# Column sums for attention, token lists sorted on TensorE, rows gathered per tile, f32 expert weights in the first expert pass, bf16 tables written in the delta stage

### Which function is being tuned?

```python
# attention: the softmax runs over an axis of length 1, so it is all ones,
# and every query gets the sum of v over the sequence
attention = jax.nn.softmax(attn_logits, axis=1)
values = jnp.einsum('bhqk,bhkd->bhqd', attention, v)
return jnp.einsum('bsf,of->bso', values, w_o)
...
# expert layer (ffn), run twice, 8 experts, top 2
logits = xm @ Wg
probs = jax.nn.softmax(logits, axis=-1)
topk_p, topk_i = jax.lax.top_k(probs, TOP_K)
order = jnp.argsort(topk_i.reshape(-1))
tok_idx = order // TOP_K
xs = xm[tok_idx]
for e in range(E):
    h = jax.nn.relu(xs @ W1[e] + b1[e])
    ye = h @ W2[e] + b2[e]
    m = (e_sorted == e)[:, None].astype(xs.dtype)
    y = y + m * ye
y = y * p_sorted[:, None]
out = zeros.at[tok_idx].add(y)
```

### Which lines change?

- Attention: PE multiplies the normalized tiles by a column of ones, so that wv and wo see one vector each. Right after, x is normalized again and the router's logits are made in the same stage; x goes to `x1_d`, its normalized rows in bf16 to `xn_d`.
- `ffn`: instead of scattering the rows, 32 matmuls of one-hot matrices give for each of the 39 tiles the list of its tokens and their probabilities. Each tile's rows are gathered from `xn_d` by an indirect DMA (five buffers), and its results, scaled by the probability, are scattered: in the first pass to `y_d`, in the second one by an accumulating DMA straight to `out`, each waiting for the one before. b2 enters by a matmul. Weights come in halves. The combine stage at the end is gone.
- The first pass gathers f32 weights with a casting DMA (the first set is loaded in the attention stage); the bf16 tables for the second pass are written in 64 casts of 1 MB during the delta stage.
- Delta stage: GpSimd adds the two result rows of `y_d` to x per tile; the diagonal matrices of the convolution are made during the first expert pass; a fifth pipeline step `gate` normalizes the output for the second pass and makes its logits (22 iterations instead of 21). The weights of the delta stage are cast from f32 straight to on-chip memory at the end of the first pass.

```diff
 @block.tensor  (attention)
-                for c in range(8):
-                    for n in range(2):
-                        i = pe.matmul(bk[n][:, :], xfA[:, (t * 8 + c) * 128:(t * 8 + c + 1) * 128],
-                                      wvT_s[:, c * D + n * 512:c * D + (n + 1) * 512],
-                                      start=(c == 0), stop=(c == 7))
+            for t in range(NT):
+                pe.wait_ge(S["xn1"], t + 1)
                 for c in range(8):
+                    i = pe.matmul(ub[c], xn1[t % 3][:, c * 128:(c + 1) * 128], ones_bf[:, 0:1],
+                                  start=(t == 0), stop=(t == NT - 1))
 ...
 @block.tensor  ffn
+                pe.wait_ge(S["rsb"], g + 1)
+                for s in range(2 * NT):
+                    i = pe.matmul(pb[3][:, 0:195], sA[:, 128 * s:128 * (s + 1)], sB[:, 195 * s:195 * (s + 1)],
+                                  start=(s == 0), stop=(s == 2 * NT - 1))
 ...
 @block.gpsimd  (start)
-            for i in range(8):
-                pool.dma_start(out=w1bfd[128 * i:128 * (i + 1), :],
-                               in_=w1r_d[128 * i:128 * (i + 1), :]).then_inc(S["wc1"], 16)
-            for i in range(8):
-                pool.dma_start(out=w2bfd[128 * i:128 * (i + 1), :],
-                               in_=w2r_d[128 * i:128 * (i + 1), :]).then_inc(S["wc2"], 16)
+            pool.dma_start(out=cols(wv_a), in_=rows(wvT)).then_inc(S["lwv"], 16)
+            pool.dma_start(out=cols(wo_a), in_=rows(woT)).then_inc(S["lwo"], 16)
+            pool.dma_start(out=w1p[0][0], in_=w1f_d[0][0:128, :]).then_inc(S["pfA"], 16)
+            pool.dma_start(out=w1p[0][1], in_=w1f_d[1][0:128, :]).then_inc(S["pfA"], 16)
+            pool.dma_start(out=w2p[0][0], in_=w2f_d[0][0:128, :]).then_inc(S["pfA"], 16)
 @block.gpsimd  ffn
+                t1, t2 = (w1f_d, w2f_d) if g == 0 else (w1h_d, w2h_d)
+                def weights(k, layer, piece):
+                    s, j = stream(k), tile_of(k)
+                    dst = (w1p if layer == 1 else w2p)[s][piece]
+                    pool.indirect_dma_start(
+                        out=dst, out_offset=None, in_=(t1 if layer == 1 else t2)[piece],
+                        in_offset=IndirectOffsetOnAxis(ap=widx[:, j:j + 1], axis=0),
+                        bounds_check=bc_w, oob_is_err=False).then_inc(S[f"gw{layer}{'AB'[s]}{piece}"], 16)
+                def tokens(k):
+                    j = tile_of(k)
+                    pool.indirect_dma_start(
+                        out=xin[k % NX], out_offset=None, in_=xn_d,
+                        in_offset=IndirectOffsetOnAxis(ap=xidx[:, j:j + 1], axis=0)).then_inc(S[f"xg{k % NX}"], 16)
+                def scatter(k):
+                    j = tile_of(k)
+                    off = IndirectOffsetOnAxis(ap=yidx[:, j:j + 1], axis=0)
+                    if g == 0:
+                        pool.indirect_dma_start(out=y_d, out_offset=off, in_=ysb[k % NY], in_offset=None,
+                                                bounds_check=bc_y, oob_is_err=False).then_inc(S[f"ys{k % NY}"], 16)
+                    else:
+                        if k > 0:
+                            pool.wait_ge(S[f"ys{(k - 1) % NY}"], 16 * ring(NY, k - 1, g))
+                        pool.indirect_dma_start(out=out, out_offset=off, in_=ysb[k % NY], in_offset=None,
+                                                compute_op=ALU.add).then_inc(S[f"ys{k % NY}"], 16)
+                for k in range(NTI + 1):
+                    n = NTI * g + k
+                    if k < NTI:
+                        nx = after(k)
+                        pool.wait_ge(S["hmm"], 4 * n + 2)
+                        if nx < NTI:
+                            weights(nx, 1, 0)
+                        elif g == 0 and stream(k) == 0:
+                            pool.dma_start(out=cols(wk_s), in_=rows(wkT)).then_inc(S["cwk"], 16)
+                        pool.wait_ge(S["hmm"], 4 * n + 4)
+                        if nx < NTI:
+                            weights(nx, 1, 1)
 ...
+                        if k + NX < NTI:
+                            tokens(k + NX)
+                    if k > 0:
+                        nx = after(k - 1)
+                        pool.wait_ge(S["ymm"], 2 * n - 1)
+                        if nx < NTI:
+                            weights(nx, 2, 0)
 ...
+                        scatter(k - 1)
-                for t in range(NT):
-                    for s in range(2):
-                        pool.indirect_dma_start(
-                            out=xs_d, out_offset=IndirectOffsetOnAxis(ap=posu[:, s * NT + t:s * NT + t + 1], axis=0),
-                            in_=xall[:, t * D:(t + 1) * D], in_offset=None).then_inc(S["xsc"], 16)
 @block.gpsimd  delta stage
+            def combine(u):
+                pool.wait_ge(S["cld"], 16 * (u + 1))
+                pool.wait_ge(S["cy0"], 16 * (u + 1))
+                pool.wait_ge(S["cy1"], 16 * (u + 1))
+                pool.tensor_tensor(rtile[:, :], rtile[:, :], ND[:, :], ALU.add).then_inc(S["csx"], 1)
+                pool.wait_ge(S["csx"], u + 1)
+                pool.tensor_tensor(rtile[:, :], rtile[:, :], DP[:, :], ALU.add).then_inc(S["cx2"], 1)
+                    if i in range(16) and s in (0, 4, 6, 10):
+                        src, dst, r = CASTS[4 * i + (0, 4, 6, 10).index(s)]
+                        pool.dma_start(out=dst[r:r + 64, :], in_=src[r:r + 64, :]).then_inc(S["wc"], 16)
+                    if tl is not None and tl + 1 < NT and s == 13:
+                        combine(tl + 1)
 @block.tensor  delta stage
+            def gate(s, t):
+                if s == 6:
+                    pe.wait_ge(S["cgx"], t + 1)
+                    pe.wait_ge(S["tr"], TU["h", t] - 1)
+                    for c in range(8):
+                        i = pe.transpose(pbt[:, 128 * c:128 * (c + 1)], x3n[:, 128 * c:128 * (c + 1)], id_bf[:, :])
+                    i.then_inc(S["tw"], 1)
```

More of the change, by code:

```diff
@@ L27 @@
 BIGV = 1.0e9
+NX = 5
+NY = 4
+NB = 4
+GC = 895
+RND = 12582912.0
+SEED = 1597463007.0
+POOL_T = (3, 7, 11, 15)
 class Tick:
@@ new lines, in build_nc @@
+        hT = [mix[:, (7 + 2 * i) * D:(9 + 2 * i) * D] for i in range(2)]
+        ysb = [mix[:, (11 + 2 * i) * D:(13 + 2 * i) * D].bitcast(F32) for i in range(NY)]
+        wv_a, wo_a = mix[:, 0:8 * D], mix[:, 8 * D:16 * D]
+        abc = mix[:, 7 * D:9 * D].bitcast(F32)
+        zer = mix[:, 17 * D:19 * D].bitcast(F32)
+        xn1 = [wA[:, (29 + i) * D:(30 + i) * D] for i in range(3)]
+        sA = mix[:, 7 * D:11 * D]
+        sB = mix[:, 11 * D:11 * D + 6240]
+        sE = mix[:, 11 * D + 6240:11 * D + 7488]
@@ L271, in build_nc @@
         u6 = lambda n, t: 7 * t + O6[n] + 1
+        CASTS = [(src, dst, 64 * r) for r in range(16) for src, dst in
+                 ((w1f_d[0], w1h_d[0]), (w1f_d[1], w1h_d[1]), (w2f_d[0], w2h_d[0]), (w2f_d[1], w2h_d[1]))]
         names = (
[L275 to L283, removed]
@@ new lines, in _ @@
+            sp.wait_ge(S["x1s"], 16 * NT)
+            sp.wait_ge(S["oz"], 16)
+            barrier(sp, 1)
+            sp.dma_start(out=ccon[:, :], in_=ccon_d).then_inc(S["cco"], 16)
+            sp.dma_start(out=rtile[:, :], in_=x1_d[0:128, :]).then_inc(S["cld"], 16)
+            sp.dma_start(out=ND[:, :], in_=y_d[0:128, :]).then_inc(S["cy0"], 16)
+            sp.dma_start(out=DP[:, :], in_=y_d[T:T + 128, :]).then_inc(S["cy1"], 16)
+            for i in ITERS:
+                tl, fb, tp, ts, tg = stage(i)
+                if tl is not None:
+                    sp.wait_ge(S["cx2"], tl + 1)
+                    sp.dma_start(out=x2_d[128 * tl:128 * (tl + 1), :], in_=rtile[:, :]).then_inc(S["cx2s"], 16)
+                if tg is not None:
+                    sp.wait_ge(S["cgx"], tg + 1)
+                    sp.dma_start(out=xn_d[128 * tg:128 * (tg + 1), :], in_=x3n[:, :]).then_inc(S["cxs"], 16)
+                if ts is not None:
+                    if ts > 0:
+                        sp.wait_ge(S["cso"], 16 * ts)
+                    sp.wait_ge(S["cx2s"], 16 * (ts + 1))
+                    sp.dma_start(out=rr[:, :], in_=x2_d[128 * ts:128 * (ts + 1), :]).then_inc(S["crr"], 16)
+                if tl is not None and tl + 1 < NT:
+                    u = tl + 1
+                    if tp is not None:
+                        sp.wait_ge(S["b6w"], u6("Z3", tp))
+                    else:
+                        sp.wait_ge(S["cx2"], u)
+                    sp.dma_start(out=ND[:, :], in_=y_d[128 * u:128 * (u + 1), :]).then_inc(S["cy0"], 16)
+                    sp.dma_start(out=DP[:, :], in_=y_d[T + 128 * u:T + 128 * (u + 1), :]).then_inc(S["cy1"], 16)
+                    sp.wait_ge(S["cxl"], u)
+                    sp.wait_ge(S["cx2s"], 16 * u)
+                    sp.dma_start(out=rtile[:, :], in_=x1_d[128 * u:128 * (u + 1), :]).then_inc(S["cld"], 16)
+                if i == 18:
+                    sp.wait_ge(S["tw"], TU["v", NT - 1])
```

(111 more changed lines are left out.)

1008 lines of the change are left out of this document (439 added, 569 removed).

### Where does the old version spend its time?

One profiled execution on the slowest core, in us unless ns is written; L12 is line 12 of the kernel. 1 busy time (PEld: TensorE's weight loads), 2 busy tenths in 40 slices (PEclk: granted clock), 3 DMA queues, 4 the chain that ended last, 5 costly groups with the idle time before them and its releaser, 6 DMA issues.

```text
span 3325.6 us, 54141 instructions; the slowest of 8 cores (3262.9 to 3325.6 us)
## 1 busy us (share of the span) xinstructions
PE 2068.3 (62%) x20816; PEld 1564.9 (47%) x20816; DVE 986.6 (30%) x2315; ACT 718.8 (22%) x1850; POOL 627.6 (19%) x848
## 2 busy tenths in 40 slices
PE   0370000022489999970199999999744299999970
PEld 0120000020357776750088888888622267767750
DVE  1412000033112222212445555555435022222214
ACT  1300000030011211110144554544413012211110
POOL 1000000004112222103322233232213112112204
PEclk9995555555799999985599999999955699999995
DMA  9999999999841112369600111100034741141269
GB/s 193 115 115 115 114 116 113 113 159 242 307 159 55 59 59 100 108 201 294 175 27 25 35 40 40 40 20 27 27 121 152 266 147 62 59 150 59 75 225 303
DMA packets 104427, 399.99 MB, mean 120 GB/s; under 512 B 33553, under 2 KB 34786, under 8 KB 99058
## 3 DMA queue, kind: packets, MB, share of 16 engines
q0 software_dynamic: 51520, 231.47, 35.8%
q1 hardware_dynamic: 52658, 165.06, 14.5%
HBM read 928.50 MB, written 185.34 MB: 335 GB/s over the span
## 4 chain that ended last, share of the span: by engine, by line
PE 52%; another core or an unknown queue 20%; DMA 12%; DVE 5%; ACT 3%; issue 3%; SPq 2%; POOL 2%; DVEq 0%; ACTq 0%; POOLq 0%
PE pb L516 16%; PE pb L500 15%; DMA w1A<-ys_d,posu 4%; PE pb L751 4%; PE pb L552 4%; DMA xall<-xs_d 4%; PE pb L770 2%; PE pbt L733 2%; SPq L327 1%; PE pbt L482 1%; PE pb L666 1%; DMA xs_d<-xall,posu 1%; DMA ioc_s<-ioc 1%; PE pb L653 1%
## 5 line engine op out<-in xcount | busy, mean ns | idle before, releaser
L442 PE MATMUL pbt<-id_bf,xall 128*128 128x128 bf16 x256 | 32.4, 306 | 515.1 <-ACT xall L853 514.8
L516 PE MATMUL pb<-w2A,xall 128*128 128x512 bf16 x1280 | 297.2, 393 | 9.4 <-DMA w2A<-w2bfd,widx 8.3
L1249 DVE TENSOR_SCALAR xall<-pb,b1c 128x128 bf16<-128x128 f32 x624 | 175.9, 344 | 419.8 <-PE pb L500 419.7
L500 PEld LDWEIGHTS pb<-xall,w1A 128*128 128x128 bf16 x5120 | 292.8, 98 | 11.7 <-issue 2.7
L500 PE MATMUL pb<-xall,w1A 128*128 128x128 bf16 x5120 | 296.1, 221 | 2.3 <-DVE xall L1228 2.3
L885 ACT ACTIVATE xall<-pb,b1c 128x128 bf16<-128x128 f32 x624 | 178.0, 368 | 499.3 <-PE pb L500 499.3
L500 PEld LDWEIGHTS pb<-xall,res 128*128 128x128 bf16 x4864 | 274.6, 98 | 12.3 <-issue 3.8
L500 PE MATMUL pb<-xall,res 128*128 128x128 bf16 x4864 | 277.8, 219 | 3.5 <-DVE xall L1228 3.5
L516 PE MATMUL pb<-res,xall 128*128 128x512 bf16 x1216 | 270.7, 381 | 0.0
L442 PEld LDWEIGHTS pbt<-id_bf,xall 128*128 128x128 bf16 x256 | 24.7, 137 | 518.3 <-issue 518.2
L1502 POOL DMA_INDIRECT b1c<-b1r,bidx x78 | 78.2, 1003 | 714.0 <-PE pb L500 497.6
(11 more groups left out here) (272 smaller groups left out, 3598.5 us busy)
## 6 DMA issues: line engine op xcount, KB each, us to landing
ys_d<-xall SPq DMA_DIRECT2D x78, 512.0 KB, 3.2
w1bfd<-w1r POOLq DMA_DIRECT2D x8, 4096.0 KB, 180.0
w2bfd<-w2r POOLq DMA_DIRECT2D x8, 4096.0 KB, 491.3
x_d<-res SPq DMA_DIRECT2D x48, 512.0 KB, 30.0
xall<-xs_d SPq DMA_DIRECT2D x78, 256.0 KB, 3.7
res<-x_d SPq DMA_DIRECT2D x4, 4096.0 KB, 22.6
xs_d<-zero SPq DMA_DIRECT2D x1, 9984.0 KB, 645.8
res<-x SPq DMA_DIRECT2D x1, 8192.0 KB, 51.6
```

The costliest lines, as they stand in the source:

```text
L442: i = pe.transpose(pts[t % 2][:, c * 128:(c + 1) * 128], xall[:, t * D + c * 128:t * D + (c + 1) * 128], id_bf[:, :])
L500: i = pe.matmul(pb[q][:, cc * 128:(cc + 1) * 128], w1[:, c * HF + (4 * q + cc) * 128:c * HF + (4 * q + cc + 1) * 128], xT[k % 2][:, c * 12 ...
L516: i = pe.matmul(pb[4 + m][:, :], hT[k % 2][:, c * 128:(c + 1) * 128], w2[:, c * D + m * 512:c * D + (m + 1) * 512], start=(c == 0), stop=( ...
L1249: i = v.tensor_scalar(hT[k % 2][:, m * 128:(m + 1) * 128], pb[q][:, cc * 128:(cc + 1) * 128], b1c[k % 4][:, m:m + 1], 0.0, ALU.add, ALU.max)
```

### How fast was the old version?

| | before |
|---|---|
| time, median of 3 | 3334.87 us |
| profiled execution, span of its slowest core | 3325.6 us |
| spans of the 8 cores | 3262.9 to 3325.6 us |
| mean granted TensorE clock, dies 0 and 1 | 0.824, 0.827 |
| PE busy | 2068.3 us (62%) |
| DVE / ACT / POOL busy | 986.6 / 718.8 / 627.6 us |
| software DMA queue (q0) | 231.47 MB, 35.8% of 16 engines' span |
| hardware DMA queue (q1) | 165.06 MB, 14.5% |

### Did it help?

Faster: a run takes 21.9% less time than it did.

The changed kernel takes 0.7806 of the time of the kernel before, with a 95% interval of 0.7759 to 0.7854. Its five times lie between 2593.65 and 2711.53 us; the three near 2705 us are of executions in which one die ran at a lower granted clock, and the comparison leaves them out, so that 2593.65 and 2598.84 us are the two that count. The profiled execution took 2598.84 us, and its slowest core, core 3, spans 2597.1 us.

A forecast was written before the change was run, and what follows sets the result against it. Full DMA engines casting expert tables bound the time until 702 us; the expert loops and delta stage were PE-bound. Terms 185 + 740 + 45 + 870 + 60 + 620 + 15 = 2535 us; forecast 2540 us, range 2430 to 2690 us.

The forecast's parts named there:

- main cause: Front: the expert table casts leave it, so it takes 185 us instead of 878.
- The rival: Front, follow-up runs only: the wait for the zero fill, not the casts, made it long; no chance given.
- The front: Stretch up to the first expert matmul: estimated at 185 us instead of 878 once the table casts leave.
- the list of what remains in the front: Front: x, column sums, two weight loads of 18.8 us each, a second normalization and the router, 185 us.
- The first pass: First expert loop: casting gathers beside tokens and results do not hide wholly, 740 us instead of 614.
- about eight such loads: First expert loop: casting gathers of 8.4 MB for each new expert, together 525 to 600 us.
- The duration of a load: First expert loop: one casting gather of 8.4 MB takes 66 us at 128 GB/s, or 75 us.
- The gap and delta stage: Between the expert loops: gap shrinks from 165 to 45 us, delta stage grows from 804 to 870 us.
- fit, but slow its small loads: Delta stage: 67 MB of casts, about 525 us of DMA, fit at a DMA share of 0.09; 870 us with added work.
- Second routing, second pass and tail: From second routing to the end: 176 us become 60, second loop 594 grows to 620, last combine 95 becomes 15.
- The feared chain of accumulating scatters: Second loop: 39 serial scatters of 35 us make it 1365 us, whole about 3410 with slower delta; slower overall: 0.02.

### Why was the prediction right, and where its terms were off?

The forecast was 2540 us with a range of 2430 to 2690 us, and the changed kernel takes 2594 to 2599 us. The direction and the main cause held. The sum of the stages came out 62 us short on the slowest core, core 3 (2535 against 2597), by misses that partly cancelled; on core 0, from whose trace the forecast was read, it came out 57 us short.

**The main cause held: the casts of the expert tables, 67 MB written, leave the front.** The forecast said that the DMA engines bound the first 702 us while PE worked 91 us. With the casts put back into the attention stage, and all else changed, the first expert matmul moved from 246 to 824 us and the kernel took 3033.6 us instead of 2597.1: 436 of the 728 us that the profiled spans differ by hang on where the casts stand. The rival, the hold of the zero fill on the stage's end, was taken away from the kernel before: the attention stage then ended at 285 us, and still the first expert matmul came at 887 us, since GpSimd waited for the last cast until 711 us. That stage's arithmetic was the old one and was done by 285 us, so it did not make the long front either.

The other 292 us are read from the stages of the run with the casts in front, against the kernel before. Its second routing has 102 us less (74 us against 176), as no row scatter stands there, and its second pass with the tail has 73 us less (616 against 689), as no combine follows. The gap with the delta stage has 62 us less (907 against 969), the front 54 us (824 against 878), the first pass 1 us. These parts were not tried one by one; the 54 us hold the column sums, the zero fill and the row scatter, among others.

**The front was forecast at 185 us and took 246 us on the slowest core, 193 on core 0.** The step that failed is the list of what remains in the front: it names the two weight loads of the attention and none of the experts' first weights. The changed kernel loads expert 0's weights ahead of the routing; three cores started their experts at 193 to 200 us and five at 238 to 247 us. Without that load all eight started at 216 to 223 us. On the five the load is thrown away, and the tokens of the first tile stand in one queue behind a second casting gather: 58 us of wait on core 3, from 186 to 244 us. The bytes show it: core 3 moved 18.1 MB from 180 to 288 us, two sets of weights (W1 and W2 of one expert in bf16, 8.4 MB) and the tokens of five tiles, and core 7, one of the three, 10.0 MB from 180 to 236 us, one set and the tokens.

**The first pass was forecast at 740 us and took 659 on core 3 (to its last matmul) and 690 on core 0.** The failed step is "about eight such loads" of an expert's weights. On core 3 GpSimd's queue moved 54 MB in the pass; tokens (39 x 0.26 MB) and results (39 x 0.52 MB) make 31 MB of it, and the delta stage's own weights were issued in it too, so the rest is under three sets of 8.4 MB. On core 0 it moved 72 MB, so four to five sets at most. The profile before held this: GpSimd's queue of core 0, which then carried the weights and little else, moved 35 MB in the first pass, about four sets. That a set is gathered so seldom must come from how the tokens fall to the experts, which was not read out. The duration of a load was oversized as well: a casting gather alone in the engines wrote 167 GB/s, 50 us for a set, where the forecast had 66 to 75. What f32 gathers do cost is 46 us on core 3, where the pass took 613 us with bf16 tables, and 62 us on core 0 (690 against 628).

Two rates can be compared by what they mean at the DRAM, if a cast reads 4 bytes where it writes 2. The casts from DRAM to DRAM wrote 42.5 MB from 200 to 600 us of the kernel before, 106 GB/s; three times that, and 7 GB/s of zero fill, makes 326 GB/s. The casting gather into on-chip memory wrote 167 GB/s from 192 to 240 us of core 3 and read twice that, 335 GB/s. The Trainium skill, in "DMA: Bandwidth & Descriptors", section "Where 436 GB/s comes from", puts the HBM share of a core at about 358 GB/s. By that rule both rates would be near one limit, and the traces here agree with it to within a tenth; that the DRAM and not the DMA engines is what binds was not tried.

**The gap and delta stage was forecast at 915 us and took 1007 on core 3 (from the pass's last matmul) and 1006 on core 0.** The step that failed was that the casts "fit, but slow its small loads": the direction was right and the size was not. Without the casts the stage took 907 us, so they cost about 100 us. About 60 us of this lie at its start, where loads of x take 18 to 28 us each and everything waits for them (from the end of the first pass to the first output store 248 us with casts, 188 without). The rest is in the iterations, which took 52.5 to 54.0 us on the eight cores with the casts and 49.2 us on all of them without. The loads of x landed in 15.4 us instead of 3.3. The place of the gate's small DVE operations matters little: moved to the end of each step, they gave 0.2 us in an iteration with the casts away. With the casts in place they gave 0.7 to 1.9 us on six cores, where two executions of the same stage differ by up to 1.4 us, and 3 to 4 us on two, the two on which GpSimd's wait for x had fallen to less than half. The added work costs 2.4 us in an iteration with the casts and the order on DVE both out of the way (49.0 us against 46.6).

**Second routing, second pass and tail** were forecast at 60, 620 and 15 us and took 68, 604 and 12 on core 3 (71, 620 and 12 on core 0). The feared chain of accumulating scatters, each waiting for the one before, did not slow the pass: PE was busy 597 of its 604 us.

### What carries over to other kernels?

A stretch with idle compute and full DMA engines is shortened by moving its transfers to where the engines are idle, and the gain is the stretch less what they cost there: here 578 us at the front against about 100 us in the delta stage and 46 us in the first pass. Before pricing repeated loads by count, read how many bytes their queue moved in the stretch: here 35 MB where eight sets would be 67. A queue keeps its order: what a stage needs soon should be issued ahead of bulk transfers or from another queue, and a prefetch on a guess costs the cores where it fails, here 17 to 29 us. And read an effect on all cores: an edit that shortened the iteration by 3.8 us on the core first looked at did so on two of eight.

### What did the runs show of the hardware?

- An issue can block its engine. The zero fill as one DMA of 2 KB rows took 0.4 us to issue from SyncE's queue; as two DMAs of 1 KB rows, over the same 10 MB, the second stood there 619 us, so that a wait taken out of the program came back in the queue. The number of DMAs and the size of rows changed together, so which of the two did it is open.
- A few bytes behind bulk on one GpSimd queue wait for all of it: the router's weights, 16 KB issued at 286 us behind the casts, landed after 425 us. From SyncE's queue, issued at 285 us with the engines just as full, 348 KB landed in at most 48 us.
- Casts of 1 MB beside a stage's small loads make these slow, and not evenly: 512 KB of x landed in 15.4 us instead of 3.3, and the iterations of the delta stage, 49.2 us on all eight cores without the casts, spread from 52.5 to 54.0 us with them.
